# First attention: the normalisation of x on ScalarE, its offset on VectorE, and ScalarE's bank copies first in a unit

### What is the reference?

```python
x = x + _L0_xattn_ref(_layernorm(x, axis=-1), ctx_1024, ctx_1024, ...)   # the part that is changed
x = x + _L0_ffn_ref(_layernorm(x, axis=-1), ...)
x = x + _L1_xattn_ref(_layernorm(x, axis=-1), ctx_1024, ctx_1024, ...)
x = x + _L1_ffn_ref(_layernorm(x, axis=-1), ...)

def _layernorm(x, axis=-1, eps=1e-05):
    m = jnp.mean(x, axis=axis, keepdims=True)
    v = jnp.var(x, axis=axis, keepdims=True)
    return (x - m) / jnp.sqrt(v + eps)

def _L0_xattn_ref(queries, keys, values, Wq, bq, Wk, bk, Wv, bv, Wo, bo):   # H = 16, D_K = 128
    q = _split_heads(queries @ Wq + bq)
    k = _split_heads(keys @ Wk + bk)
    v = _split_heads(values @ Wv + bv)
    scores = jnp.einsum('bhqd,bhkd->bhqk', q, k) / jnp.sqrt(jnp.float32(D_K))
    weights = jax.nn.softmax(scores, axis=-1)
    o = jnp.einsum('bhqk,bhkd->bhqd', weights, v)
    return o.transpose(0, 2, 1, 3).reshape(b_, s_, D_K) @ Wo + bo
```

### Which lines change?

ScalarE normalises x as x times the reciprocal deviation plus an offset, both one value per row, in unit 5 for the group after next. VectorE makes the offset, minus mean times reciprocal deviation, for four sequences in one instruction. The statistics move from unit 5 to unit 1 and x is loaded one step earlier. On ScalarE the copies of oT and of the values move from ahead of unit 4's and unit 5's copy of the probabilities to unit 3 and unit 4, behind that copy and ahead of the exponential. On VectorE the rests of keys and queries come first in units 1 and 3. On TensorE the keys and the transposes of x come behind the unit's weighting. On GpSimd `norm` stands ahead of all of `spread_keys`.

```diff
         with nc.Block() as block:
             @block.sync
             def _(sp):
-                def load(g, p, before):
+                def load_x(g, p, before):
                     if before is not None:
                         hold(sp, x_in[p], 16 * before, passed)
+                    sp.dma_start(xg(g), x[bass.ds(g * GB, GB)].rearrange("b p d -> p b d")).then_inc(x_in[p], 16)
+
+                def load_ctx(g, p, before):
+                    if before is not None:
                         hold(sp, ctx_in[p], 16 * before, passed)
                         hold(sp, vals_done, g - 1, passed)
-                    sp.dma_start(xg(g), x[bass.ds(g * GB, GB)].rearrange("b p d -> p b d")).then_inc(x_in[p], 16)
                     sp.dma_start(ctx[:, p], ctxT[:, bass.ds(g * GB, GB), :]).then_inc(ctx_in[p], 16)
 
                 def spread_k(g, p):
...
                                          q_parts[p, r // 2][:, at:end].rearrange("(j i) c -> i j c", j=QUADS)
                                          ).then_inc(q_four[part], 16)
 
-                load(0, 0, None)
+                load_x(0, 0, None)
+                load_ctx(0, 0, None)
                 sp.dma_start(par[:, 0:FIRST_COLS], pack[:, 0:FIRST_COLS]).then_inc(params_in, 16)
-                load(1, 1, None)
+                load_x(1, 1, None)
+                load_ctx(1, 1, None)
                 sp.dma_start(par[:, FIRST_COLS:], pack[:, FIRST_COLS:]).then_inc(later_params_in, 16)
-
-                def step(g, p, before):
+                load_x(2, 0, 1)
+
+                def step(g, p, before, x_before):
+
                     spread_k(g, p)
                     spread_q(g, p)
                     if before is not None:
-                        load(g + 2, p, before)
-                step(0, 0, 1)
-                step(1, 1, 1)
-                with sp.Fori(1, G // 2 - 1) as h:
-                    step(2 * h, 0, h + 1)
-                    step(2 * h + 1, 1, h + 1)
-                step(G - 2, 0, None)
-                step(G - 1, 1, None)
+                        load_ctx(g + 2, p, before)
+                    if x_before is not None:
+                        load_x(g + 3, 1 - p, x_before)
+                step(0, 0, 1, 1)
+                step(1, 1, 1, 2)
+                with sp.Fori(1, G // 2 - 2) as h:
+                    step(2 * h, 0, h + 1, h + 1)
+                    step(2 * h + 1, 1, h + 1, h + 2)
+                step(G - 4, 0, G // 2 - 1, G // 2 - 1)
+                step(G - 3, 1, G // 2 - 1, None)
+                step(G - 2, 0, None, None)
+                step(G - 1, 1, None, None)
                 for p in range(2):
                     sp.wait_ge(x_in[p], 16 * (G // 2))
                     sp.wait_ge(ctx_in[p], 16 * (G // 2))
...
                 def step(g, p, after_next=True):
 
                     add_bo(g + 1)
-                    spread_keys(g + 1, 1 - p, (0, 1))
                     if after_next:
                         norm(g + 2)
-                    spread_keys(g + 1, 1 - p, (2, 3))
+                    spread_keys(g + 1, 1 - p, range(GB))
 
                 step(0, 0)
                 with pool.Fori(0, G // 2 - 2) as h:
...
                     for b in range(GB):
                         nc.vector.bn_aggr(mv[:, b, :], stats[:, b, :]).then_inc(aggr_done, 1)
 
-                def normalise(g, batches):
+                def offsets(g):
+
                     dve.wait_ge(rstd_done, g + 1)
                     if later(g, 1):
-                        dve.wait_ge(xT_done, g)
-                    for b in batches:
-                        nc.vector.tensor_scalar(xn[:, b, :], xg(g, b), mv[:, b, 0:1], rstd[:, b:b + 1],
-                                                ALU.subtract, ALU.mult).then_inc(xn_done, 1)
+                        dve.wait_ge(xn_done, GB * g)
+                    nc.vector.scalar_tensor_tensor(offset[:], mv[:, :, 0], -1.0, rstd[:], ALU.mult, ALU.mult
+                                                   ).then_inc(offset_done, 1)
 
                 def keep_values(g, p, part, bank=psM):
                     dve.wait_ge(v_done, 3 * g + part + 1)
...
                                             ALU.add).then_inc(x_done, 1)
 
                 stats_of(0, 0, 0)
-                normalise(0, range(GB))
+                offsets(0)
                 dve.wait_ge(params_in, 16)
                 rest_of_keys(0, psS[0][:, 0])
                 nc.vector.memset(vx[0][:], 0.0).then_inc(vx_clear, 1)
...
                     for u in range(UNITS):
                         if prev and u == 0:
                             keep_values(g, p, 2)
+                        if nxt and u == 1:
+                            rest_of_keys(g + 1)
+                        if nxt and u == (3 if prev else 4):
+                            rest_of_queries(g + 1)
                         if nxt and u >= UNITS - 2:
                             keep_values(g + 1, 1 - p, u - UNITS + 2)
                         if u < UNITS - 2:
...
                             shift(g + 1, u + 2 - UNITS)
                         if prev and u == 4:
                             residual(g - 1)
-                        if nxt and u == 0:
-                            rest_of_keys(g + 1)
-                            if prev:
-                                normalise(g + 1, (2, 3))
                         if u % 2 == 0 and (prev or u):
                             divide(g if u else g - 1, p if u else 1 - p, (u // 2 - 1) % GB)
                         if nxt and not prev and u == 1:
-                            normalise(1, range(GB))
-                        if nxt and u == (2 if prev else 3):
-                            rest_of_queries(g + 1)
-                        if nxt and after_next and u == 5:
+                            offsets(1)
+                        if nxt and after_next and u == (1 if prev else 3):
                             stats_of(g + 2, p, again)
-                        if nxt and after_next and u == UNITS - 1:
-                            normalise(g + 2, (0, 1))
+                        if nxt and after_next and u == (3 if prev else 5):
+                            offsets(g + 2)
                         if not prev and u == 5:
                             set_ones(1)
                         if not nxt and u == 2:
...
 
             @block.scalar
             def _(act):
+                def normalise(g):
+
+                    act.wait_ge(offset_done, g + 1)
+                    if later(g, 1):
+                        act.wait_ge(xT_done, g)
+                    for b in range(GB):
+                        nc.scalar.activation(xn[:, b, :], xg(g, b), ACT.Identity, bias=offset[:, b:b + 1],
+                                             scale=rstd[:, b:b + 1]).then_inc(xn_done, 1)
+
                 def keep_xT(g):
                     act.wait_ge(xT_done, g + 1)
                     if later(g, 1):
...
                         act.wait_ge(wo_done, g)
                     nc.scalar.activation(oT[:], psM[:], ACT.Identity, bias=P("bv0")).then_inc(oT_kept, 1)
 
+                normalise(0)
                 act.wait_ge(consts, 5)
                 act.wait_ge(params_in, 16)
                 keep_kh(0, psS[0][:, 0])
...
                 exponentials(0, 0)
                 exponentials(0, 1)
 
-                def step(g, p, prev=True, nxt=True):
+                def step(g, p, prev=True, nxt=True, after_next=True):
 
                     for u in range(UNITS):
-                        if nxt and u == 5:
-                            keep_vals(g + 1)
-                        if prev and u == 4:
-                            keep_oT(g - 1)
                         keep_pT(g, u)
                         if nxt:
                             if u == 0:
...
                                 keep_xT(g + 1)
                             if u == (2 if prev else 3):
                                 keep_qh(g + 1)
+                            if u == 4:
+                                keep_vals(g + 1)
+                        if prev and u == 3:
+                            keep_oT(g - 1)
+                        if nxt and not prev and u == 1:
+                            normalise(1)
+                        if nxt and after_next and u == 5:
+                            normalise(g + 2)
                         if u < UNITS - 2:
                             exponentials(g, u + 2)
                         elif nxt:
                             exponentials(g + 1, u + 2 - UNITS)
-                over_groups(act, lambda g: step(g, 0, prev=False), step, lambda g: step(g, 1, nxt=False))
+                step(0, 0, prev=False)
+                with act.Fori(0, G // 2 - 2) as h:
+                    step(2 * h + 1, 1)
+                    step(2 * h + 2, 0)
+                step(G - 3, 1)
+                step(G - 2, 0, after_next=False)
+                step(G - 1, 1, nxt=False)
                 keep_oT(G - 1)
 
             @block.tensor
...
```

(12 more changed lines are left out.)

### What did one profiled run look like?

How to read it: one execution, slowest core, us unless ns; L and a number is a source line. 1 busy time by engine, 2 the same in 40 slices (tenths; PEclk the granted TensorE clock), 3 DMA queues, 4 the chain that set the end, 5 groups by cost and what they waited for, 6 DMA issues and landing times. The chain is left out here.

```text
span 1095.9 us, 23787 instructions
## 1 busy us (share of the span) xinstructions
PE 925.1 (84%) x6274; PEld 815.3 (74%) x6274; DVE 694.7 (63%) x2352; ACT 530.2 (48%) x1052; POOL 627.0 (57%) x495
## 2 busy tenths in 40 slices
PE   3999999899998996999789888872399999899981
PEld 2888888888888895899556566552399999798981
DVE  3778888878888886776377667665145445344440
ACT  1545555555555553555244545441255555455540
POOL 4644444544454434433125777777387878787776
PEclk9799999999999997999767878775699999999996
DMA  6443444445443323000102322222254555454443
GB/s 196 112 109 108 119 119 128 118 129 129 116 107 107 104 82 141 33 0 1 59 16 65 90 74 74 80 70 75 62 71 65 70 70 68 58 66 60 64 56 29
DMA packets 105128, 90.49 MB, mean 83 GB/s; under 512 B 11425, under 2 KB 97442, under 8 KB 104930
## 3 DMA queue, kind: packets, MB, share of 16 engines
q1 hardware_dynamic: 80002, 71.43, 24.0%
q0 software_dynamic: 24960, 18.11, 12.4%
q10 hardware_dynamic: 128, 0.53, 0.2%
HBM read 54.44 MB, written 37.85 MB: 84 GB/s over the span
## 5 line engine op out<-in xcount | busy, mean ns | idle before, releaser
L1704 POOL DMA_INDIRECT out<-d_y,d_numbers x144 | 233.3, 1620 | 74.6 <-issue 39.6
L335 POOL TENSOR_TENSOR a_kbd<-a_kfour,par 128x1232 fp32r<-128x1232 f32 x64 | 143.8, 2268 | 92.6 <-DMA a_kfour<-k_parts 92.6
L707 PEld LDWEIGHTS a_psO<-a_vx,a_probsT 128*128 128x128 f32 x1280 | 157.8, 194 | 18.0 <-issue 13.4
L1770 ACT ACTIVATE d_hT<-d_psU,d_w 128x256 f32<-128x256 f32 x288 | 130.6, 474 | 81.2 <-PE d_psU L1810 77.0
L707 PE MATMUL a_psO<-a_vx,a_probsT 128*128 128x72 f32 x1280 | 163.2, 275 | 3.1 <-DVE a_o L454 3.1
L1810 PE MATMUL d_psU<-d_xT,d_w 128*128 128x256 f32 x576 | 152.7, 389 | 10.5 <-DVE d_w L1726 8.5
L1819 PEld LDWEIGHTS d_psY<-d_w,d_hT 128*128 128x128 f32 x1152 | 152.5, 193 | 7.6
L1228 POOL DMA_INDIRECT rows<-c_drow,c_slot x128 | 124.3, 971 | 50.8 <-issue 34.7
L1819 PE MATMUL d_psY<-d_w,d_hT 128*128 128x128 f32 x1152 | 153.0, 276 | 0.0
L578 ACT ACTIVATE a_probs<-a_shifted 128x616 f32<-128x616 f32 x128 | 91.8, 717 | 88.3 <-DVE a_shifted L442 85.8
L1810 PEld LDWEIGHTS d_psU<-d_xT,d_w 128*128 128x128 f32 x576 | 100.1, 193 | 21.8 <-issue 11.4
(11 more groups left out here) (200 smaller groups left out, 1533.9 us busy)
## 6 DMA issues: line engine op xcount, KB each, us to landing
a_qfour<-q_parts SPq DMA_DIRECT2D x128, 128.0 KB, 3.0
a_kfour<-k_parts SPq DMA_DIRECT2D x64, 154.0 KB, 3.2
d_xt<-rows SPq DMA_DIRECT2D x72, 130.0 KB, 2.2
W<-weights SPq DMA_DIRECT2D x8, 578.0 KB, 7.9
X<-x_in SPq DMA_DIRECT2D x16, 256.0 KB, 3.3
q_parts<-a_qh SPq DMA_DIRECT2D x16, 256.0 KB, 3.0
q_parts<-a_ql SPq DMA_DIRECT2D x16, 256.0 KB, 2.0
out<-X SPq DMA_DIRECT2D x16, 256.0 KB
```

What stands on the lines that cost most here:

```text
L335: nc.gpsimd.tensor_tensor(kbd[p][:, b].rearrange("p j (h k) -> p j h k", k=KEYS), k4[:, :, b * KEYS:(b + 1) * KEYS].unsqueeze(2).to_broadc ...
L707: last = mm(psO[:, half * 128:half * 128 + VALUES], probsT[u % 2][:, c * 128:(c + 1) * 128], vx[p][:, c, 2 * b + half, 0:VALUES], start=c ...
L1704: nc.gpsimd.indirect_dma_start(out, bass.IndirectOffsetOnAxis(ap=numbers[k][:, j:j + 1].bitcast(U32), axis=0), y[k][:, j, :], None, comput ...
L1770: nc.scalar.activation(hT[k % 2][:, c, :], psU[c][:, 0:TT], ACT.Gelu, bias=w[k][:, 2 * FF + c:2 * FF + c + 1]).then_inc(gelu_done, 1)
```

### How fast was the old version?

| | before |
|---|---|
| time, median of 3 runs (lowest to highest) | 1099.54 us (1095.72 to 1099.71) |
| the profiled execution's own time, and its span | 1097.63 us, 1095.9 us |
| TensorE, VectorE, ScalarE, GpSimd busy, whole span | 925.1, 694.7, 530.2, 627.0 us |
| the same in the stretch from 100 to 380 us, in the first attention | 253.51, 234.16, 154.62, 131.66 us of 280 |
| granted TensorE clock in that stretch, as a share of full speed | 1.00 |

### What was expected?

The prediction took TensorE to set the pace in the first attention's steady part; 2.05 us of waits less 0.2 us, 1.85 us over 15 groups, gave 1099.5 - 28 = 1071.5 us, predicted as 1071 us, range 1060 to 1087.

### Did it help?

Change in run time: -2.5%.

The changed kernel took 1071.06 us (median of four runs, 1068.76 to 1072.44) against 1098.51 us for the kernel before on the same chip: a ratio of 0.9752, with a 95% interval of 0.9724 to 0.9779. The forecast of 1071 us was met almost to the microsecond.

What follows compares the result with a forecast made beforehand.

Steps and rivals of the forecast that it cites:

- these two the only ones: First attention, steady part: TensorE idles only for kept values, 1.08 us, and the oT copy, 0.97 us, per group.
- given back 0.2 us: Per group: x transposes leave less work before the queries, and statistics in unit 1 push unit 2's division later.
- The slower way that the prediction named: Normalisations delay unit 5's exponentials, late xT keeping stalls queries: 2.6 us new waits a group, about 1108 us; slower 0.04.
- The copy of oT: Output projection's 0.97 us wait should go: oT copied before an exponential, TensorE meanwhile doing scores and transposes.
- The key projection: Its 1.08 us wait per group should go wholly: VectorE is free earlier, and the projection comes after a weighting.
- 2.4 us of normalising: VectorE, each group: four normalisations of 591 ns removed, 2.4 us.
- An activation of 128x128: ScalarE, unit 5: four normalising activations a group, estimated at 0.38 us each, 1.5 us per group.
- The offset: VectorE: one added 128x4 instruction per group, perhaps 0.1 us.
- the sum: First attention: 2.05 us of waits less 0.2 us gives 1.85 us a group, over 15 groups 28 us.

### Why was the prediction right, and where its steps missed?

**The main cause.** In the steady loop of the first attention TensorE set the pace and stood idle for two things per group: 1.08 us until VectorE had kept the values, ahead of the key projection, and 0.97 us until ScalarE had copied oT, the transposed output of the group before, ahead of the output projection. In the changed kernel both waits are gone, and a group went from 24.77 to 22.64 us (median). That is 2.1 us, of which the prediction had 1.85. Over all, 27.3 us of the span went, 25.3 of them in the first attention.

**The third wait.** The prediction called these two the only ones. TensorE's list for the kernel before, 100 to 380 us, has a third:

```profile
PE a_psO L707 <- DVE a_o L454: 2.9, 12, 0.3
```

It is 0.24 us each time, until VectorE has made the division that the next weighting needs. In the changed kernel it is 0.43 us (4.7 in 11), 0.19 us more. The prediction had given back 0.2 us, in part because statistics in an earlier unit would make a division late. The size fits, and the three waits together then account for 1.86 of the 2.1 us; the rest stands in no line of the list. But the statistics as the cause of the longer wait are not shown: with the normalisation put back on VectorE they stand in the same early unit, and the wait came five times only, at 0.2 us. The slower way that the prediction named, ScalarE held up by the normalisations, did not come: among the waits of TensorE's matmuls in the steady stretch of the changed kernel none is for ScalarE.

**The copy of oT.** The prediction said that the copy ahead of an exponential ends its wait. With ScalarE's copies of oT and of the values alone moved in the kernel before, the group fell by 0.91 us to 23.86 us and the kernel took 1079.7 us, 0.9938 of the kernel before beside it (0.9887 to 0.9990). With these two copies alone put back in the changed kernel, a wait of 0.98 us for oT returned. The groups took 23.35 us, 0.7 us over the changed kernel's median and 1.0 us over its four shortest. The time of that kernel was still 1072.6 us, as it has no group like the changed kernel's longest, which is described below.

**The key projection.** The prediction gave two reasons for this wait to go, a VectorE that is free earlier and a key projection behind a weighting, and did not tell them apart. The second reason alone does not carry it. With TensorE's order and ScalarE's copies moved, and VectorE left as before, the keys did not wait, but the next weighting waited up to 1.62 us for the division, which VectorE makes behind the rest of the keys and two normalisations; the groups took 24.37 us and the kernel 1095.7 us. The first reason does carry it: with ScalarE normalising, TensorE in its old order and the offset made on GpSimd, the keys did not wait for the values either, the groups took 22.24 us and the kernel 1066.2 us.

**What VectorE was freed of.** The prediction counted 2.4 us of normalising per group as VectorE's work. About 1.0 us of it was waiting. Where a pair of normalisations began while GpSimd spread the keys, it took 1.55 us, otherwise 0.59 us. With the normalisation back on VectorE in the changed kernel, where GpSimd spreads in one piece and is done before, one took 340 ns and not 591, groups took 22.34 us and the kernel 1060.6 us. So ScalarE's normalising is one way to clear VectorE ahead of the values and the division, and not a needed one; the statistics in an earlier unit, the undivided spread and the order on VectorE, with TensorE's new order, do it too. Which of these does most was not tried apart. Whether that kernel is faster than the changed one is open as well: it did not run beside the changed one, and its ratio to the kernel before, 0.957 to 0.998, holds the changed kernel's 0.975.

**The sizes that missed.** An activation of 128x128 was put at 0.38 us and took 0.488. The Trainium skill has it nearer: ScalarE: Activation LUTs, section "What ACT_TABLE_LOAD costs", gives 186 ns, 0.833 ns a column and some 93 ns for each operand of one value per row; an estimate from that, for 128 columns with scale and bias from memory, is 479 ns, and the trace agrees. The offset was put at 0.1 us: it takes 0.15, or 2.2 when it begins under GpSimd's spread. In the changed kernel's profile that happened once in the steady stretch, in a group of 24.17 us. With TensorE's order put back it happened in eight of eleven groups, in each of which TensorE waited 1.2 to 1.7 us for VectorE's residual, and in four groups of that trace the clock fell as well; that kernel took 1079.0 us.

**What it did not see.** TensorE also waited for a transfer that the sum left out, the spread of the next group's queries. Once this took 2.21 us; 1.7 us behind that wait the clock fell to 0.50, for ten microseconds, and that group took 29.73 us, 7 us over the median. Why the transfer came late is open. The shorter loop alone does not explain it: with the normalisation back on VectorE the groups are shorter still, 22.34 us, and TensorE has no such wait in them.

**What was luck.** The sum was 15 groups at 1.85 us, and the time met it because errors cancelled. The 13 groups from the third copy of the keys to the last should have given 24 us and gave 19.3, because of the long group among them. Outside them the sum had two groups, 3.7 us, and 8.0 us went. In a second profile of the same kernel, without such a long group, the 13 groups gave 26.0 us, and all the rest came out 0.3 us longer than in the kernel before.

### What carries over to other kernels?

When the engine that sets the pace has few waits, their sum per round can be a good forecast (here 2.05 us, and 2.1 measured), but check for each which instruction stands ahead of the one it waits for, and what the next one in that queue is: moving the waiting step back alone moved the wait on to the division here. Before an instruction is moved to another engine, see whether its mean length mixes two kinds, short ones and ones that stand behind a neighbour; moving the neighbour may give as much. A tiny new instruction can cost as much as the one that it stands behind: here 0.15 us became up to 2.26, behind one of 2.27.

### What did the runs show of the hardware?

A VectorE instruction on four columns, the offset, took 152 ns, or up to 2.26 us when it began while GpSimd multiplied 1232 columns. In one group it ran from 211.37 to 213.52 us and GpSimd's instruction from 211.23 to about 213.50 us, so the two ended together. The Trainium skill states this in SBUF — State Buffer, section "Who interferes with whom": a VectorE instruction with two SBUF inputs contends with a GpSimd instruction that reads SBUF, and the ports that the two share are an exclusive lock. The traces here agree, with 2.15 us against 0.15. The normalisations were slower under the same GpSimd instruction too, with 1.55 against 0.59 us a pair.

TensorE's granted clock fell to 0.50 behind a wait of 2.21 us in an otherwise full stretch and came back to full at about 109 us: it was 1.00 in the window from 93 to 96 us, 0.50 from 99 to 108 us and 0.90 from 108 to 111 us. Where it fell within the steady groups of other runs, it also stood behind a wait of TensorE: behind one of 1.74 us with the old order of TensorE and the offset on GpSimd, behind four of nine waits of 1.45 to 1.67 us with the old order alone, and behind two of thirteen of 1.53 to 1.63 us with the two moves of order alone made to the kernel before. In the second profile of the changed kernel, whose longest wait for the spread queries was 1.28 us, it did not fall there. That the wait caused the fall was not tried.
